# Token rows flipped and copied ahead in the first stage, and the opening reordered with ones multiplied on TensorE in its gaps

### What does this kernel compute?

```
h = ln(x, pw_g[path], pw_b[path]); h = ln(h, cp_g[comp], cp_b[comp])
t = ln(x, tm_g[time], tm_b[time]); s = ln(x, ms_g[scale], ms_b[scale])
m, n, r = (x + mlp_ln(state) for the three side states)   # one vector for each batch row
w = softmax(aw)
cat = [w0*h, w1*t, w2*m, w3*n, w4*r, w5*s]                # 6 * 256 wide
c = ln(silu(cat @ int_W1 + int_b1) @ int_W2 + int_b2) * int_g + int_be
logits = c @ router_w.T + router_b; gates = softmax(top 2 of logits)
out = x + sum over the 2 experts e: gate_e * (silu(c @ gate_e.T) * (c @ up_e.T)) @ down_e.T
```

### What was edited?

In the opening, ScalarE does the side activations ahead of the low parts of the gains; VectorE splits the weights, the side norm and the side bias in another order, and works on tokens of group 2 and on the later one-hot columns inside group 0; GpSimd gathers the pathway rows and takes its powers in another order; TensorE multiplies ones 20 times before its first work, 16 times behind the first flip and 5 times behind the router bias (before: twice), and takes the side vectors ahead of the first gains. In the loop, `flip_tokens` and `turned_x` of group g + 2 are done at the end of group g instead of those of g + 1 at its beginning. In the last group the first slot's gather stands ahead of the norm's power, and two of the four last weight splits move behind `rows_out` or further.

```
--- before.py
+++ after.py
@@ -364,7 +364,7 @@
             sp.dma_start(codes[:, :], row_codes).then_inc(hot_in, 16)
             sp.dma_start(id_sb[:, first], id_rows[:, first]).then_inc(hot_in, 16)
             sp.dma_start(x_sb[:, GT:2 * GT], x_tiles[:, GT:2 * GT]).then_inc(x1_in, 16)
-            for dst, src in ((side_w2, mlp_w2), (side_rows, mlp_rows)):
+            for dst, src in ((side_rows, mlp_rows), (side_w2, mlp_w2)):
                 sp.dma_start(dst[:], src).then_inc(side2_in, 16)
             sp.dma_start(bias_sb[:, 0:3, :, :], bias_t).then_inc(bias_in, 16)
             sp.dma_start(x_tr[:, 0:1], x_groups[:, 0:1]).then_inc(x_tr_dma[0], 16)
@@ -498,7 +498,7 @@
             pool.wait_ge(pool_const, n)
             pool.wait_ge(ident_ready, 1)
             pool.tensor_copy(ident16[:], ident[:]).then_inc(consts_ready, 1)
-            gather_pw(range(2, 5))
+            gather_pw(range(2, 7))
 
             def input_low(g, n):
 
@@ -530,18 +530,14 @@
             def group(g):
 
                 opening = isinstance(g, int) and g == 0
-                if not opening:
-                    rstd_c_and_x(g - 1, g + 2, g * 2 + 5 if not isinstance(g, int) or g < NG - 1 else g * 2 + 4)
-                if opening:
-                    gather_pw([12])
-                if isinstance(g, int) and g == 1:
-                    gather_pw([14, 15])
-                if has(g - 2):
-                    back_low(g - 2)
                 if not has(g + 1):
                     pool.wait_ge(c_stored, 16 * (NE // GT))
                     pool.wait_ge(early_gather, 1)
                     gather_slot(0)
+                if not opening:
+                    rstd_c_and_x(g - 1, g + 2, g * 2 + 5 if not isinstance(g, int) or g < NG - 1 else g * 2 + 4)
+                if has(g - 2):
+                    back_low(g - 2)
                 if has(g - 1):
                     back_affine(g - 1)
                 if not has(g + 1):
@@ -555,31 +551,30 @@
                     rstd_h(g + 2)
                 if opening:
                     rstd_h(2)
-                    gather_pw([13])
-
-            rstd_h(0)
+                    gather_pw([12, 13])
+                if isinstance(g, int) and g == 1:
+                    gather_pw([14, 15])
 
             pool.wait_ge(w1_scaled, 6)
             pool.tensor_tensor(w1x, w1[:, 2], w1[:, 3], ALU.add).then_inc(w1_summed, 1)
+            pool.wait_ge(side_var, 1)
+            pool.tensor_tensor(side_rs[:], side_ve[:], neg_half[0:SB, 0:1], ALU.pow).then_inc(side_rstd, 1)
             pool.wait_ge(w1_summed, 1)
             pool.tensor_tensor(w1x, w1x, w1[:, 4], ALU.add).then_inc(w1_ready, 1)
-            gather_pw([5])
             input_low(0, 0)
             input_low(0, 1)
-
-            pool.wait_ge(side_var, 1)
-            pool.tensor_tensor(side_rs[:], side_ve[:], neg_half[0:SB, 0:1], ALU.pow).then_inc(side_rstd, 1)
+            rstd_h(0)
+            gather_pw([7])
             rstd_c_and_x(-1, 1, 3)
-            input_low(0, 2)
-
             pool.wait_ge(w2_in, 32)
             pool.tensor_tensor(router_g[:], router_sb[:], cols[:, 8:10, None].to_broadcast([P, KC, E]), ALU.mult)\
                 .then_inc(router_ready, 1)
-            gather_pw([6, 7])
+            gather_pw([8])
+            input_low(0, 2)
+            gather_pw([9, 10])
             rstd_h(1)
-            gather_pw([8])
+            gather_pw([11])
             rstd_c_and_x(-1, 2, 5)
-            gather_pw([9, 10, 11])
             groups(pool, group)
             gate_steps = 0
 
@@ -708,13 +703,6 @@
 
             act.wait_ge(gains_in, 16)
             act.activation(gains3, gain_f, ACT.Copy).then_inc(gain_part, 1)
-            act.wait_ge(w1_late_in, 16)
-            for i in (2, 3, 4):
-                scale_w1(i)
-            act.wait_ge(gain_rest, 1)
-            for q in (2, 1):
-                act.activation(gains3[32 * q:32 * q + 32], gain_f[32 * q:32 * q + 32], ACT.Copy).then_inc(gain_part, 1)
-
             act.wait_ge(side_in, 16 * 3)
             act.wait_ge(side_h_done, 1)
             act.wait_ge(ident_ready, 1)
@@ -722,8 +710,14 @@
                 for k in range(KC):
                     act.activation(side_h[:, m, k, m * B:(m + 1) * B], ps_side_h[:, m, k, :], ACT.Silu,
                                    bias=cols[:, 2 + 2 * m + k:3 + 2 * m + k]).then_inc(side_silu, 1)
+            act.wait_ge(gain_rest, 1)
+            for q in (2, 1):
+                act.activation(gains3[32 * q:32 * q + 32], gain_f[32 * q:32 * q + 32], ACT.Copy).then_inc(gain_part, 1)
+            act.wait_ge(w1_late_in, 16)
+            for i in (2, 3, 4):
+                scale_w1(i)
+
             turned_x(0)
-            norm_h(0)
 
             def split_high(q):
 
@@ -779,14 +773,14 @@
                     for k in range(KC):
                         silu(g, k)
                 else:
-                    if has(g + 1):
-                        turned_x(g + 1)
+                    if not has(g + 1):
+                        split_high(g - 1)
                     norm_c(g - 1)
                     silu(g, 0)
                 if has(g + 1):
                     turned_h(g + 1)
                     input_high(g + 1, 0, 2)
-                    if has(g + 2):
+                    if has(g + 2) and not opening:
                         norm_x(g + 2)
                 else:
                     spread_iota(1)
@@ -795,23 +789,27 @@
                     flip_c(g - 1)
                 if has(g + 1):
                     input_high(g + 1, 2, 3)
+                if not has(g + 1):
+                    split_high(g)
                 if not opening:
                     c_high(g - 1)
                 if isinstance(g, int) and g == 1:
                     act.wait_ge(stage_ready, NPC)
                     act.wait_ge(hot_ready, 2)
-                if not opening:
+                if not opening and has(g + 1):
                     split_high(g - 1)
                 if has(g + 2):
+                    turned_x(g + 2)
                     norm_h(g + 2)
                 elif has(g + 1):
                     act.wait_ge(h_step, NG * 6 - 4)
                     spread_iota(0)
                 else:
-                    for q in (g, NPC, NPC + 1):
+                    for q in (NPC, NPC + 1):
                         split_high(q)
 
             input_high(0, 0, 2)
+            norm_h(0)
             turned_h(0)
             input_high(0, 2, 3)
             norm_h(1)
@@ -995,9 +993,8 @@
                     v.tensor_scalar(xn[:, j], x_sb[:, ds(g * GT + j, 1), :].rearrange("p a d -> p (a d)"),
                                     mean_var[:, 0, j, 0:1], rstd[:, 0, j:j + 1], ALU.subtract, ALU.mult).then_inc(xn_ready, 1)
 
-            def pathway(g, ranked=-1):
-
-                rank = has(ranked)
+            def pathway_rows(g, rank=-1):
+
                 dve.wait_ge(xn_ready, g * GT + GT)
                 if isinstance(g, int) and g < 4:
                     dve.wait_ge(pw_dma[g], 16 * GT)
@@ -1006,18 +1003,21 @@
                 if has(g - 1):
                     dve.wait_ge(inputs_ready, g * 3)
                 v.tensor_tensor(h1, xn, pw[:, ds(g * GT, GT), 0:D], ALU.mult).then_inc(h_step, 1)
-                if rank:
-                    rank_values(ranked)
+                if has(rank):
+                    rank_values(rank)
                 dve.wait_ge(h_step, g * 6 + 1)
                 v.tensor_tensor(h1, h1, pw[:, ds(g * GT, GT), D:2 * D], ALU.add).then_inc(h_step, 1)
-                if rank:
-                    rank_places(ranked)
+
+            def pathway_variance(g, rank=-1):
+
+                if has(rank):
+                    rank_places(rank)
                 dve.wait_ge(h_step, g * 6 + 2)
                 dve.sem_inc(dve_held, 1)
                 for j in range(GT):
                     v.bn_stats(stats[:, 2, j], h1[:, j]).then_inc(h_step, 1)
-                if rank:
-                    rank_top(ranked)
+                if has(rank):
+                    rank_top(rank)
                 dve.wait_ge(h_step, g * 6 + 4)
                 dve.sem_inc(dve_held, 1)
                 for j in range(GT):
@@ -1025,6 +1025,10 @@
                 dve.wait_ge(h_step, g * 6 + 6)
                 v.tensor_scalar(var_eps[:, 2], mean_var[:, 2, :, 1], EPS, None, ALU.add).then_inc(hvar_ready, 1)
                 v.tensor_scalar(neg_mean[:, 2], mean_var[:, 2, :, 0], -1.0, None, ALU.mult).then_inc(hvar_ready, 1)
+
+            def pathway(g, rank=-1):
+                pathway_rows(g, rank)
+                pathway_variance(g, rank)
 
             def gained(g, n):
 
@@ -1084,33 +1088,30 @@
             dve.wait_ge(x0_in, 16)
             variance_x_c(0, -1)
             norm_x(0)
+            w1_low_parts()
             gain_parts()
-            pathway(0)
             dve.wait_ge(hot_in, 32)
             hot_columns(slice(0, 2 * GW))
+            pathway_rows(0)
             gain_low()
-            w1_low_parts()
+            side_norm()
```

(71 more changed lines are left out.)

94 lines of the change are left out of this document (47 added, 47 removed).

### What does the profiler show before the change?

How to read it: one execution, slowest core, us unless ns; L and a number is a source line. 1 busy time by engine, 2 the same in 40 slices (tenths; PEclk the granted TensorE clock), 3 DMA queues, 4 the chain that set the end, 5 groups by cost and what they waited for, 6 DMA issues and landing times.

```text
span 460.0 us, 15024 instructions
## 1 busy us (share of the span) xinstructions
PE 408.2 (89%) x5132; PEld 376.2 (82%) x5132; DVE 276.4 (60%) x588; ACT 215.6 (47%) x375; POOL 249.6 (54%) x281
## 2 busy tenths in 40 slices
PE   0689699898868998999999999999999999999960
PEld 0457488677658998999999999999999999999950
DVE  2787787787847878655665566564665556433320
ACT  5714465656483532454454544545445455332320
POOL 4777687788675417767776776433323233242221
PEclk9999799999897999899999999999999999999995
DMA  8997161111123345547666566554544411111121
GB/s 275 328 383 264 61 239 48 46 46 58 57 68 93 97 117 165 148 124 180 152 170 153 148 152 160 131 128 117 97 115 111 91 13 20 18 11 23 11 23 12
DMA packets 24476, 53.50 MB, mean 116 GB/s; under 512 B 3622, under 2 KB 12198, under 8 KB 24140
## 3 DMA queue, kind: packets, MB, share of 16 engines
q1 hardware_dynamic: 15580, 36.92, 26.6%
q0 software_dynamic: 8432, 14.56, 15.8%
q10 hardware_dynamic: 432, 1.57, 0.9%
HBM read 46.35 MB, written 8.91 MB: 120 GB/s over the span
## 4 chain that ended last, share of the span: by engine, by line
PE 64%; DVE 12%; issue 8%; POOL 4%; ACT 4%; DMA 3%; SPq 1%; ACTq 0%; DVEq 0%; POOLq 0%
PE bank L1606 40%; PE bank L1622 19%; POOL rstd L441 2%; DMA w_lo<-in_gains 2%; PE bank L1532 2%; DVE area_n L1008 1%; ACT area_n L672 1%; DVE w_hi L1038 1%; DVE stats L1018 1%; PE bank L1662 1%; DVE w_lo L950 1%; DVE area_n L1012 1%; DMA out<-area_n,idx_end 1%; DVE w_lo L1077 1%; ACT w_hi L749 1%
## 5 line engine op out<-in xcount | busy, mean ns | idle before, releaser
L1606 PE MATMUL bank<-area_h,w_hi 128*128 128x128 f16 x2240 | 194.1, 220 | 1.7 <-DVE area_h L1162 1.3
L1606 PEld LDWEIGHTS bank<-area_h,w_hi 128*128 128x128 f16 x2240 | 153.4, 99 | 3.7 <-DVE area_h L1162 1.4
L1606 PE MATMUL bank<-area_h,w_lo 128*128 128x128 f16 x1120 | 155.1, 220 | 0.0
L828 ACT ACTIVATE area_h<-area_h 128x512 f16<-128x512 f32 x70 | 44.1, 630 | 131.4 <-DVE area_h L1205 117.4
L1622 PE MATMUL bank<-w_hi,area_h 128*128 128x256 f16 x560 | 103.0, 273 | 0.6 <-DVE area_h L1210 0.6
L1606 PEld LDWEIGHTS bank<-area_h,w_lo 128*128 128x128 f16 x1120 | 87.0, 99 | 0.0
L1077 DVE SCALAR_TENSOR_TENSOR w_lo<-staged,w_hi (+1 forms) x64 | 62.0, 1008 | 40.7 <-ACT w_hi L730 40.6
L1622 PE MATMUL bank<-w_lo,area_h 128*128 128x256 f16 x280 | 76.3, 273 | 0.0
L635 POOL DMA_INDIRECT out<-area_n,idx_now x33 | 58.7, 1778 | 28.9 <-POOL area_n L629 28.9
L1210 DVE TENSOR_TENSOR area_h<-area_h 128x512 f16<-128x512 f32 x70 | 49.1, 702 | 26.4 <-ACT area_h L828 26.4
L526 POOL DMA_INDIRECT area_x<-c_rows,gather_i x44 | 48.7, 1107 | 24.9 <-issue 23.8
(11 more groups left out here) (223 smaller groups left out, 530.6 us busy)
## 6 DMA issues: line engine op xcount, KB each, us to landing
staged<-in_moe_w SPq DMA_DIRECT2D x56, 384.0 KB
staged<-in_moe_w SPq DMA_DIRECT2D x2, 1536.0 KB, 15.2
c_rows<-w_lo SPq DMA_DIRECT2D x8, 256.0 KB, 2.2
area_h<-in_x SPq DMA_DIRECT2D x1, 1536.0 KB, 19.1
area_x<-in_x_cols SPq DMA_DIRECT2D x5, 256.0 KB, 2.8
w_lo<-in_int_w ACTq DMA_DIRECT2D x1, 768.0 KB, 6.8
w_hi<-in_mlp_w SPq DMA_DIRECT2D x1, 768.0 KB
area_x<-in_x_cols SPq DMA_DIRECT2D x1, 768.0 KB, 21.3
```

Of the source, the lines that this page charges most:

```text
L828: act.activation(h_hi[:, h * HF:(h + 1) * HF, :], hidden[:, h, :].rearrange("p (c n) -> p c n", c=HF), ACT.Copy).then_inc(h_hi_done, 1)
L1606: last = mm(ps[:, f * P:(f + 1) * P], part[:, col:col + P], rows[:, xp * KC + k, :], start=(i == 0), stop=(i == 3 * KC - 1))
```

### How fast was the old version?

| what | value |
|---|---|
| median of 3 runs | 461.71 us (459.17 to 463.47) |
| profiled execution: its own time, its span | 462.41 us, 460.0 us |
| TensorE busy | 408.2 us, 89% of the span |
| VectorE, ScalarE, GpSimd busy | 276.4, 215.6, 249.6 us |
| TensorE busy in 0 to 15 us, 15 to 40 us, 40 to 55 us | 3.45, 18.61, 10.07 us |
| granted TensorE clock in 40 to 55 and 55 to 70 us | 0.88, 0.89 of full speed |
| TensorE busy in 90 to 110 us (mid first stage) | 16.31 of 20 us |
| TensorE busy in 175 to 440 us (experts) | 263.24 of 265 us |

### Faster or slower?

The edit cost 1.8% of the run time.

The changed kernel took 471.24 us (467.72 to 476.42) where the kernel before took 462.07 us (459.17 to 463.47) beside it: a ratio of 1.0178, with a 95% interval of 1.0131 to 1.0225 (the ratio leaves out the disturbed execution of 476.42 us). It is slower by about 8 us, where 7 us less were forecast. The profiled execution took 467.72 us with a span of 465.8 us (before: 462.41 and 460.0 us), the shortest one of the changed kernel, so the traces show 5.8 us of the loss.

The account below looks back on a forecast made before the run. The first stage was taken as bound by dependence chains across engines, with TensorE nearly gap-free through the experts from 142.9 us. Opening, ones and last group summed as 461.7 - 3 - 1 - 3 = 454.7 us; predicted 455, range 449 to 460 us.

Parts of the forecast that it names:

- the opening forecast at minus 3 us: Opening, first stage: bias table about 4 us earlier, about 1 us lost again through pathway_variance(1) behind it; minus 3 us.
- What the first stage saves should reach the end almost whole.: From 142.9 us TensorE is nearly gap-free through the experts, so savings before that reach the end almost whole.
- The ones give back up to 1 us of clock.: Opening's waits filled with ones; granted clock 0.88 and 0.89 between 40 and 70 us; up to 1 us back.
- The loop: 0 us.: Middle groups, 12.91 us cycle: flipping ahead lies beside the cycle and shortens only TensorE's wait; 0 us.
- The last group: minus 3 us.: Last group before the experts: first gather goes first and two weight splits leave its path; minus 3 us.
- The strongest way to the other side: Low-clock ones, added group 0 VectorE work and last group's late norm lose about 7 us; near 467 us; slower chance 0.07.

### Why was the prediction wrong?

The forecast was 455 us; the kernel took 471.24 us, 1.0178 of the kernel before. The slowdown has two main causes, and the forecast counted no cost for either. The late pathway gathers of tiles 14 and 15 cost through SyncE's order: moved alone in the kernel before, they made it 1.04% slower (465.49 us). The 39 added multiplications of ones cost mainly through their number and so their code: added to the kernel before as products one column wide, in a time when TensorE waits for a load, they made it 1.11% slower (467.04 us). With both taken out of the changed kernel it took 460.56 us, 0.9997 of the kernel before. The third step that failed, the opening forecast at minus 3 us, is what kept that from being faster: with VectorE's part of it put back as well it took 456.94 us, 0.9899.

- **"What the first stage saves should reach the end almost whole."** That left out what the change does to the experts themselves. TensorE is nearly gap-free among the experts, but not free of what happens to its code. With the ones in, TensorE waited twice there, 4.4 us in all (before 0.3 us), at 312 and 388 us, and the instruction queue loaded 24 blocks instead of 23. With 39 one-column products instead of wide ones the waits were 5.6 us and the time 469.51 us, like the changed kernel's; with the ones as before they were 0.4 us and the time 463.50 us. With all the wide ones kept but written as loops there were 23 blocks and 1.3 us of waits, and the time was 467.06 us, 1.0114 of the kernel before. That is about half of what taking them out gave back; 1.2 us of the rest aren't explained, so how much of the ones' cost is code stays open beyond that. The Trainium skill, page Runtime: NRT & Kernel Launch, section Instruction fetch mechanics, says that instructions are refilled in blocks of 16 KiB and that a taken branch to a place outside the blocks held forces a fetch before execution goes on. The trace agrees on the size of the blocks (24 in 0.39 MB), it shows a block load under way at the start of both waits (from 386.76 to 387.79 us at the wait of 387.62 to 390.21 us), and it shows the waits at or near the first product of an expert's slot, where the program's loops branch. Which branch missed which block was not tried, so this mechanism is argued; that the added instructions alone cost is shown.

- **The ones give back up to 1 us of clock.** They did not. In the changed kernel the side products take 2.75 us right behind the ones. Without the ones, behind a wait of 1.18 us, they take 4.32 us; the profile's granted clock reads 1.00 in both stretches, so the slower level shows only in the products' own times. But the 16 ones in front take 5.30 us at a granted clock of 0.68, and the two nearly cancel: the side products end at 21.0 us with the ones and at 21.4 us without, and the pathway multiplication of group 3 starts at 61.35 us with the ones and at 61.78 us without, which is less than traces of one opening differ among themselves (60.26 to 61.75 us with the wide ones unrolled). Between 40 and 55 us, where the clock was to be gained, the granted clock fell to 0.66 from 0.88: TensorE waited there, 3.8 us in one piece, for ScalarE's norm and copy of group 1. With the ones taken out it was 0.54 there, so they didn't cause the fall.

- **The loop: 0 us.** This step put the loop's share at nothing, as flipping ahead lies beside the cycle. The cycle of a middle group was read rightly (12.99 against 12.91 us), and the flip ahead shortens no cycle. What was left out is that the diff also moves two gathers to the end of group 1. That term was at nothing without a reason. SyncE waits for these gathers before it issues the copy of x to out, and the next load and the first store stand behind that. The store went out at 82.40 instead of 71.26 us, ScalarE waited for it 8.00 us instead of 1.26 us, and from group 3's multiplication to group 7's it took 4.2 us longer. With the gathers back alone the changed kernel took 465.64 us. Where only the copies of x were issued earlier, the store went out 3.1 us behind the issue of the load it waits for instead of 8.8 us, and ScalarE's wait was 1.3 us.

- **The opening: minus 3 us.** The step was: the bias table comes 4 us earlier, and 1 us of that is lost again behind it. The first link was right, the table is 4 us earlier. But its term was taken as if the table set the end of the opening. The statistics of group 1's pathway moved from 34.08 to 37.03 us behind it, ScalarE runs norm_h(1) (the norm of the same pathway rows) ahead of the first silu and so starts that at 41.04 us instead of 41.60 us, and norm_x(2), the norm of group 2's tokens that VectorE took over, waits behind a variance and a power and starts at 45.66 us; the one-hot columns put ahead of it end before the power does and cost nothing there. Group 3's pathway multiplication started 3.05 us later, not 3 earlier (in the other traces 57.45 and 57.53 us with the old opening, 60.26 to 63.22 us with the new). Put back in part, on top of the two undone costs, VectorE's order in the opening moved the time from 0.9997 to 0.9899 of the kernel before (460.56 to 456.94 us).

- **The last group: minus 3 us.** The first gather goes first and two weight splits leave the path. Right: from group 7's multiplication to the first expert layer it took 30.22 us instead of 32.97 us, 2.75 us less.

- **The strongest way to the other side** named the ones at a low clock and added VectorE work ahead of the pathway, at 467 us. The side and part of the second reason were right, the price near, which was luck: the work and the clock of the ones nearly cancel, the late norm of the last group delayed nothing (that group is 2.75 us shorter), and neither of the two largest causes was in it.

### What carries over to other kernels?

When a diff moves an instruction that another engine's queue waits for, follow that queue's whole program order behind the wait, also where the moved work itself (here a gather for a group far ahead) isn't needed yet. Filler instructions on an engine whose later program branches through long stretches of code may not be free even in idle time: look at the number of code blocks and at "issue" waits after adding any. Something made earlier pays only if what takes its old place on the same in-order engine wasn't on the path.

### What did the runs show of the hardware that was not expected?

- Thirty-nine one-column products at the start of TensorE's program, 1.20 us of work, came with two waits of 1.65 and 2.45 us for nothing that the profile knows, at 311 and 386 us. A code block was loaded from 310.51 to 311.45 us and another from 385.50 to 386.38 us. In the five profiled kernels with 24 blocks these two waits together were 4.1 to 5.6 us; in those with 23 blocks they were at most 0.4 us, except with the ones in loops (1.3 us).
- The same 16 ones took 3.62, 4.91 and 5.30 us unrolled in three traces, at granted clocks of 1.00, 0.73 and 0.68, and 6.12 us at 0.59 from a loop with one product in its body. Time times clock is 3.6 us each time, so the loop added nothing that shows.
- A 256 KB load issued right behind a copy of x from one place in memory to another needed 8.8 us from its issue until the store that waits for it went out, and 3.1 us with the copy issued 27 us ahead of it.
